# Gather lists and edge positions of a three-layer GNN: one word per edge, and look-ups by matrix products

### What does this kernel compute?

```python
for l in range(3):
    xi = x[src]
    xj = x[dst]
    e = relu((xj - xi) @ thetas[l].T + xi @ phis[l].T)
    agg = segment_max(e, src, num_segments=N)
    agg = where(agg < -1e30, 0.0, agg)
    mu, var = agg.mean(axis=0), agg.var(axis=0)
    x = relu((agg - mu) * rsqrt(var + 1e-5) * gammas[l] + betas[l])
return layernorm(x0 + x)     # x0 is the x that came in
```

### What does the change do?

The word that is sorted holds the source and the place of the edge in the input, in one class in place of three. Histogram and position table are gone. In layer 0 TensorE finds the destination of each edge: it multiplies a one-hot matrix of the row of the place (`hot`, made on VectorE from a broadcast of `place_row`) with a table of destinations, and VectorE picks the column (`pick_dst`), four tiles a group. The position of a destination among the sorted sources is found likewise: ScalarE makes signs (`sides`), TensorE multiplies them (`find`), VectorE picks and adds (`pick`); the pairs of tiles are spread over layer 0, the gap behind it, and layer 1. GpSimd keeps the eight gathers a group in layer 0 and issues four in layer 1. `keep_rows` moves from VectorE to ScalarE, and the order of the work of a group in layer 0 is new on TensorE, VectorE and ScalarE. The splitting of the weights is done between steps of the sort.

```diff
...
-    CLASSES = 3
...
+    PLACE_BITS = 15
...
-        words = [sb(f"words{s}", [P, CLASSES, WC], f32, sorting) for s in range(2)]
...
+        words = [sb(f"words{s}", [P, WC], f32, sorting) for s in range(2)]
...
+                def load_place(g):
+                    if g >= BROAD:
+                        sp.wait_ge(hot_ready, g - BROAD + 1)
+                    sp.dma_start(place_b[:, g % BROAD, :], place_row[g * GE:(g + 1) * GE].partition_broadcast(EPP)).then_inc(place_in[g % BROAD], 16)
+
+                def store_dst(g):
+                    sp.wait_ge(dst_ready, g + 1)
+                    if g >= 2:
+                        sp.wait_ge(*dst_out_of(g - 2))
+                    with nc.allow_non_contiguous_dma(reason="a column of each tile"):
+                        sp.dma_start(dst_row[g * GE:(g + 1) * GE].rearrange("(j p) -> p j", p=P), half_dst[:, G * g:G * g + G]).then_inc(dst_out[g % 2], 16)
+
+                def load_dst(g):
+                    sp.wait_ge(*dst_out_of(g))
+                    if g >= BROAD:
+                        sp.wait_ge(side_ready, g - BROAD + 1)
+                    sp.dma_start(dst_b[:, g % BROAD, :], dst_row[g * GE:(g + 1) * GE].partition_broadcast(P)).then_inc(dst_in[g % BROAD], 16)
...
-                    pool.wait_ge(hist_ready, 1)
-                    for g in range(HG):
-                        if g >= HOTS:
-                            pool.wait_ge(hot_used, g - HOTS + 1)
-                        for j in range(1, G):
-                            t = G * g + j
-                            ins = nc.gpsimd.tensor_scalar(hot_high[:, g % HOTS, j, :], iota_high[0:EPP, :], high_col[:, t:t + 1], None, ALU.is_equal)
-                        ins.then_inc(high_ready, 1)
-
-                def look_up(g):
-                    if g >= ASKED:
-                        pool.wait_ge(pos_in[g % ASKED], 64 * (g // ASKED))
-                        pool.nop(nofuse=True)
-                    for t in range(G * g, G * g + G):
-                        nc.gpsimd.indirect_dma_start(gat_pos[:, t:t + 1], None, position_table[:, :],
-                                                     bass.IndirectOffsetOnAxis(ap=gat_dst[:, t:t + 1], axis=0)).then_inc(pos_in[g % ASKED], 16)
 
...
                             pool.wait_ge(j_turned[0], g - FILLS + 1)
-                            pool.nop(nofuse=True)
+                        pool.nop(nofuse=True)
                         gather(fresh, x, gat_dst, g, j_in)
-                        if g == 0:
-                            pool.wait_ge(src_cols, 1)
-                            pool.nop(nofuse=True)
                         if g >= FILLS:
                             pool.wait_ge(i_turned, g - FILLS + 1)
                             pool.wait_ge(*own_moved_of(0, g - FILLS))
                             pool.nop(nofuse=True)
-                        gather(own, x, gat_src, g, i_in)
+                        if g:
+                            gather(own, x, gat_src, g, i_in)
 
...
-                    if layer == 1:
-                        pool.wait_ge(s_stored, 16)
-                        pool.nop(nofuse=True)
-                        for g in range(LEAD):
-                            look_up(g)
                     for g in (NG - 2, NG - 1):
                         pool.wait_ge(*row_out_of(layer - 1, g))
                     for g in range(NG):
                         if layer == 1:
-                            pool.wait_ge(pos_in[g % ASKED], 64 * (g // ASKED) + 64)
+                            pool.wait_ge(pos_ready, g + 1)
                         if g >= FILLS:
                             pool.wait_ge(j_turned[layer], g - FILLS + 1)
                         pool.nop(nofuse=True)
                         gather(fresh, agg_rows[layer - 1], gat_pos, g, j_in)
-                        if layer == 1:
-                            for ahead in asked_after[g]:
-                                look_up(ahead)
 
...
-                def sort():
-                    act.wait_ge(s_const, 1)
-                    act.wait_ge(hist_ready, 1)
-                    for g in range(HG):
-                        if g >= HOTS:
-                            act.wait_ge(hot_used, g - HOTS + 1)
-
-                        nc.scalar.activation(apart[:, g % 2, :], iota_high[0:EPP, :], ACT.Square, bias=minus_high[:, G * g:G * g + 1]).then_inc(apart_ready, 1)
-                        for j in range(G):
-                            t = G * g + j
-
-                            nc.scalar.activation(hot_low[:, g % HOTS, j, :], iota_low[0:EPP, :], ACT.Sign, bias=half_low[:, t:t + 1])
-                        act.wait_ge(apart_ready, g + 1)
-                        nc.scalar.activation(hot_high[:, g % HOTS, 0, :], apart[:, g % 2, :], ACT.Relu, bias=ones[0:EPP, 0:1], scale=-1.0).then_inc(low_ready, 1)
+                def sides(g):
+
+                    if g == 0:
+                        act.wait_ge(table_ready, 1)
+                    act.wait_ge(*broadcast_in_of(dst_in, g))
+                    if g >= 2:
+                        act.wait_ge(pos_found, G * (g - 1))
+                    nc.scalar.activation(side[:, g % 2, :], dst_b[:, g % BROAD, :], ACT.Sign, bias=row_from[:, 0:1], scale=2.0).then_inc(side_ready, 1)
 
...
+                    def keep_rows(g):
+                        act.wait_ge(row_turned[layer], g + 1)
+                        if g >= 2:
+                            act.wait_ge(*row_out_of(layer, g - 2))
+                        elif not one:
+                            act.wait_ge(*row_out_of(layer - 1, NG - 1 - (NG - 1 - g) % 2))
+                        nc.scalar.copy(rows[:, g % 2, :, :], row_ps[:, :, :]).then_inc(row_ready[layer], 1)
...
+                    if one:
+                        gathered_columns(0)
+                        own_columns(0)
+                        gathered_columns(1)
+                        for g in range(NG):
+                            if g + 1 < NG:
+                                own_columns(g + 1)
+
+                            if (g + 1 - FIRST_PAIR) % 2 == 0 and 0 <= g + 1 - FIRST_PAIR < 2 * FOUND_0:
+                                sides((g + 1 - FIRST_PAIR) // 2)
+                            if g + 2 < NG:
+                                gathered_columns(g + 2)
+                            if g:
+                                keep_rows(g - 1)
+                            activate(g)
+                        keep_rows(NG - 1)
...
+                            if layer == 1 and g % 2 and IN_1 + (g + 1) // 2 < NG:
+                                sides(IN_1 + (g + 1) // 2)
+                            if more and g:
+                                keep_rows(g - 1)
+                            activate(g)
...
-                    def count(g):
-                        pe.wait_ge(low_ready, g + 1)
-                        pe.wait_ge(high_ready, g + 1)
-                        for j in range(G):
-                            for c in range(2):
-                                ins = nc.tensor.matmul(counts[c][:, :], hot_high[:, g % HOTS, j, c * HC:(c + 1) * HC], hot_low[:, g % HOTS, j, :],
-                                                       start=(g == 0 and j == 0), stop=(g == HG - 1 and j == G - 1), skip_group_check=True)
-                        ins.then_inc(hot_used, 1)
...
+                def look_up_dst(g):
+                    pe.wait_ge(hot_ready, g + 1)
+                    for j in range(G):
+                        for s in range(2):
+                            ins = nc.tensor.matmul(row_ps[:, j, 0:EPR], hot[:, g % 2, j * P:(j + 1) * P], dst_table[:, s, :], start=(s == 0), stop=(s == 1))
+                        ins.then_inc(dst_found, 1)
+
+                def find(pair, j):
+
+                    g, tile = pair // 2, 2 * (pair % 2) + j
+                    to, count = pair_ps(pair)
+                    if j == 0:
+                        pe.wait_ge(side_ready, g + 1)
+                    if pair and j == 0:
+                        pe.wait_ge(pos_picked, 3 * pair)
+                    if j == 1 and pair < 2 * FOUND_0:
+                        pe.wait_ge(pos_picked, 3 * pair + 1)
+                    sign = side[:, g % 2, tile * P:(tile + 1) * P]
+                    for s in range(2):
+                        nc.tensor.matmul(to[j], sign, src_table[:, s, :], start=(s == 0), stop=(s == 1))
+                    nc.tensor.matmul(count[:, j:j + 1], sign, half[:, :], start=True, stop=True).then_inc(pos_found, 1)
 
...
+                    def both_products(g, m):
+                        b = g % 2
+                        if m == 0:
+                            pe.wait_ge(j_ready[0], g + 1)
+                            pe.wait_ge(i_ready[0], g + 1)
+                        if KD * g + m >= 3:
+                            pe.wait_ge(scanned[0], KD * g + m - 2)
+                        product(sum_bank(g, m), b, 0, m, True)
+                        product(sum_bank(g, m), b, 1, m, False).then_inc(v_ready[0], 1)
+
...
```

(172 more changed lines are left out.)

588 lines of the change are left out of this document (277 added, 311 removed).

### What does the profiler show before the change?

One profiled execution on the slowest core, in us unless ns is written; L12 is line 12 of the kernel. 1 busy time (PEld: TensorE's weight loads), 2 busy tenths in 40 slices (PEclk: granted clock), 3 DMA queues, 4 the chain that ended last, 5 costly groups with the idle time before them and its releaser, 6 DMA issues. The chain is left out here.

```text
span 2382.3 us, 29881 instructions
## 1 busy us (share of the span) xinstructions
PE 1928.9 (81%) x8736; PEld 1371.8 (58%) x8770; DVE 1762.3 (74%) x4001; ACT 1591.5 (67%) x3327; POOL 1347.8 (57%) x1342
## 2 busy tenths in 40 slices
PE   4773787787785777887877999997899989999874
PEld 2442666666664666776665888885444444444443
DVE  8785666666665677777777999997777777777743
ACT  8970444444443565665665999996888888888864
POOL 9964777777777777777773655550221222112246
PEclk8885999999997899999998999998999999999998
DMA  1005677777774466665665777665999999999983
GB/s 31 1 1 213 226 240 253 260 248 248 256 257 162 156 211 193 201 204 192 213 194 197 233 233 236 229 229 202 409 417 414 412 409 416 405 410 403 406 323 130
DMA packets 206023, 599.88 MB, mean 252 GB/s; under 512 B 36420, under 2 KB 90195, under 8 KB 205478
## 3 DMA queue, kind: packets, MB, share of 16 engines
q1 hardware_dynamic: 152550, 472.25, 53.3%
q0 software_dynamic: 53312, 125.73, 16.3%
HBM read 316.53 MB, written 284.22 MB: 252 GB/s over the span
## 5 line engine op out<-in xcount | busy, mean ns | idle before, releaser
L426 POOL DMA_INDIRECT fresh<-agg_rows,gat_pos x392 | 404.7, 1032 | 219.1 <-issue 109.0
L630 PE MATMUL v_ps<-x_high,w_high 128*128 128x512 f32 x1176 | 481.6, 410 | 0.3 <-DVE x_low L893 0.3
L1095 POOL DMA_INDIRECT out_dram<-slot,put_src x168 | 165.7, 986 | 553.5 <-ACT slot L1213 256.9
L632 PE MATMUL v_ps<-x_high,w_low 128*128 128x512 f32 x1176 | 466.3, 397 | 0.0
L631 PE MATMUL v_ps<-x_low,w_high 128*128 128x512 f32 x1176 | 466.1, 396 | 0.0
L1116 PE MATMUL sum_ps<-xb,ident 128*128 128x512 f32 (+1 forms) x784 | 412.1, 607 | 64.8 <-ACT xb L1213 39.7
L913 DVE TENSOR_TENSOR_SCAN top<-mask,top,v_ps 128x512 f32<-128x512 bf16 x294 | 375.6, 1278 | 87.4 <-PE v_ps L632 76.1
L1213 ACT ACTIVATE xb<-sum_ps,shiftb,rstdb 128x256 f32<-128x256 f32 (+1 forms) x784 | 371.9, 569 | 60.1 <-DVE shiftb L1189 60.1
L500 ACT ACTIVATE x_full<-xt_ps,bn_b,bn_a 128x512 f32<-128x512 f32 x196 | 142.0, 775 | 233.7 <-PE xt_ps L611 233.7
L611 PE MATMUL xt_ps<-ident,fresh 128*128 128x128 f32 x1176 | 167.3, 289 | 145.1 <-DMA fresh<-agg_rows,gat_pos 132.9
L1175 DVE BATCH_NORM_STATS2 bstatsb<-sum_ps 128x6 f32<-128x256 f32 (+1 forms) x784 | 272.6, 417 | 5.7 <-PE sum_ps L1117 2.9
(11 more groups left out here) (198 smaller groups left out, 3256.7 us busy)
## 6 DMA issues: line engine op xcount, KB each, us to landing
xb<-in_x_dram SPq DMA_DIRECT2D x130, 768.0 KB, 10.2
out_dram<-xb SPq DMA_DIRECT2D x130, 768.0 KB, 10.7
agg_cols<-agg SPq DMA_DIRECT2D x147, 512.0 KB, 2.9
agg_rows<-rows SPq DMA_DIRECT2D x98, 512.0 KB, 4.4
own<-agg_cols SPq DMA_DIRECT2D x98, 512.0 KB, 5.5
own_rows<-own SPq DMA_DIRECT2D x49, 512.0 KB, 5.7
own_f<-agg_cols SPq DMA_DIRECT2D x49, 512.0 KB, 10.1
slot<-own_rows SPq DMA_DIRECT2D x42, 512.0 KB, 10.8
```

The costliest lines, as they stand in the source:

```text
L426: nc.gpsimd.indirect_dma_start(to[:, g % FILLS, j, :], None, from_[:, :], bass.IndirectOffsetOnAxis(ap=places[:, t:t + 1], axis=0)).then_i ...
L630: nc.tensor.matmul(to[:, :], w_high[:, s, k, out_m], x_high[:, b, s, k, :], start=(start and k == 0), stop=False)
L632: ins = nc.tensor.matmul(to[:, :], w_low[:, s, k, out_m], x_high[:, b, s, k, :], start=False, stop=((one and s == 1 or not one and s == 0) ...
L1095: nc.gpsimd.indirect_dma_start(out[:, :], bass.IndirectOffsetOnAxis(ap=put_src[:, t:t + 1], axis=0), rows_of(g)[:, j, :], None, bounds_che ...
```

### How long did it take before?

| | before |
|---|---|
| median of three runs | 2383.72 us |
| profiled execution: time, span | 2384.03 us, 2382.3 us |
| VectorE: first network step | 15.34 us |
| VectorE: first `x_low` of layers 0 and 1 | 216.81 us, 763.89 us |
| busy over the span: PE, DVE, ACT, POOL | 1928.9, 1762.3, 1591.5, 1347.8 us |

### Faster or slower?

The edit cost 1.1% of the run time.

The changed kernel takes 2410.22 us (median of eight runs, 2396.58 to 2421.8) against 2384.51 us before (also eight runs). The ratio is 1.0106, with a 95% interval of 1.0086 to 1.0126: about 1% slower. The profiled execution has a span of 2408.1 us, 25.8 us over that of before.

The account below looks back on a forecast made before the run. A chain of stages, bounded by VectorE's sort before layer 0 and by GpSimd in layers 0 and 1. Gains of 90 + 85 less 10 lost make 165 us, so 2220 us, between 2170 and 2275.

Parts of the forecast that it names:

- The sort: Before layer 0, on VectorE: one class in place of three and no DRAM trip start layer 0 about 90 us earlier.
- Layer 0: GpSimd's eight gathers pace a group at about 10.4 us and stay; VectorE's picks are mostly hidden, 10 us lost.
- Layer 1: Without GpSimd's position look-ups a group falls from about 11 to 9 us; 49 groups give back about 85 us.
- The other side: Picks in VectorE's and TensorE's loop: layer 0 loses 3 us a group, layer 1 wins nothing, near 2440 us; slower: 0.04.
- The last stage: The stage that ends the kernel, claimed not to change.

### Why was the prediction wrong?

The forecast was 2220 us, 165 us less; the measured time was 2410 us, 26 us more. The main cause is the store of the destinations found in layer 0: 2 KB a group, written as 512 single values of 4 bytes. The DMA engines filled (share 1.02, from 0.74), and layer 0 grew from 533 to 674 us. With the same 2 KB written as 128 runs of 16 bytes, and all else kept, layer 0 took 518 us and the kernel 2255 us. With these stores alone added to the old kernel, its layer 0 grew by 66 us and its DMA share rose from 0.74 to 1.02.

**The sort: right, and a little small.** The forecast was that one class in place of three, without the trip of the words through DRAM, brings layer 0 forward by 90 us. It came 102 us earlier, and seven steps took 3.67 us where 7.40 us stood; the 0.53 us a step of the forecast was 0.52 us.

**Layer 0: this step failed.** The forecast said that GpSimd's eight gathers pace a group, that they stay, and that the picks on VectorE are nearly hidden, so that 10 us are lost. The part on the engines was right: with the runs of 16 bytes a group takes 10.2 us with every pick in it, at 10.4 us before, and GpSimd's gathers again follow one another with gaps of 0.30 us. What failed is that the sum had no term for the DMA engines. The stretch it read had them 0.74 busy (share times the time of a group), 7.7 us of a group's 10.4 us, and so 2.7 us of room. The change adds a broadcast of places, one of destinations every other group, and the store. By bytes the store is the smallest of them. By the DMA time that it adds, partly in the packets of others, it is far above the load of places: 4.4 to 4.5 us a group, against 0.8 us for the 125 KB of places (13.5 against 12.7 us of DMA time with and without that load). With runs of 16 bytes a group needs 9.0 us of DMA time; the 4.4 us more make 13.4 us, past 10.4 us, and DMA became the pace at 13.3 us a group.

**Layer 1: the old pace was read rightly, the new time a group failed.** The forecast was that without GpSimd's look-ups a group falls from 11 to 9 us and the layer gives back 85 us (by its own figures 49 times 2 us are 98 us). It gave 17 us, 10.6 us a group. GpSimd did stop being the pace: it made 180 issues in 470 us where it had made 339, and TensorE no longer waits for gathered rows. But the 9 us were a sum of work, and left out in what order ScalarE does it. The search writes the bank of PSUM that holds the rows turned back, and needs signs; ScalarE copies the rows and makes the signs behind the activation of a later group, and TensorE stood 43.6 us in 300 us before the search, 25.4 us of it for that copy by the trace. Without the search the layer took 409 us. With the search, and the copy and the signs both moved ahead, it took 436 us, 98 us less than in the old kernel. Moving the copy alone gave nothing, 516 us beside 519 us: TensorE stood less, 34.6 in place of 50.4 us in 300 us, now for the signs, but at a granted clock of 0.93 in place of 1.00 it was busy 17 us longer. By these single runs, about 27 of the 108 us that the search cost are its work and about 80 us this order.

**The other side.** The way to a slower kernel that the forecast named was picks in the loop of VectorE and TensorE: 3 us a group, 147 us, lost in layer 0, nothing won in layer 1, and 2440 us in all. Its numbers nearly came, 141 us lost and 17 us won, but in layer 0 by chance: with the same picks and the stores in longer runs nothing of the 141 us was left. In layer 1 the search did hold TensorE, through ScalarE's order. The last stage changed by 2 us, as forecast, and layer 2 by 2 us.

**What the store hid.** With the store as runs of 16 bytes alone, the kernel took 2255 us, inside the forecast's 2170 to 2275 us. That would have been right in part by luck: layer 1 gave 16 us in place of 85, and the sort and layer 0 together 118 us in place of 80.

### What carries over to other kernels?

Give the DMA engines a line of their own in the sum: share times the time of one iteration is what they need, and what is left is the room. Price a small transfer by its number of separate pieces and not by its bytes, and ask whether another order of the same data makes the pieces longer; here ScalarE could read the other order, at 1.22 us in place of 0.72 us every second group, and the pace of a group did not change for it. When work moves to an engine with a full queue, look at what stands ahead of it there and who waits for it, and move every operation on that chain: moving one of two gave nothing here.

### What did the runs show of the hardware?

- A store of 512 single values of 4 bytes to DRAM, added to each group of the old kernel, raised the DMA time of a group by 4.4 us of all 16 DMA engines. Spread over the values this is 0.14 us of one engine for each (4.4 x 16 / 512), but it is not the time of the small packets alone: 2.8 us of the 4.4 us lie in the queue of the gathers, whose packets took 0.25 us of an engine in place of 0.13 us (share x 300 us x 16 / packets).
- The Trainium skill, "DMA: Bandwidth & Descriptors", section "Specifications", names 512 bytes as the smallest transfer that reaches line rate and says that below it the engine reads, modifies and writes. By that rule the runs of 16 bytes would be slow too. They are, to judge by the numbers here, far cheaper as a whole than the single values, by 4.5 us a group; how the engine handles a single piece no run here shows.
- The queue that issues can be held too. In the changed kernel's timeline of the DMA queue of SyncE, the same store of rows took 7.31 us to issue in one group and 0.43 us in the next; in 300 to 600 us its median was 0.92 us, where it took 0.39 to 0.44 us before the change. A full DMA share alone does not do it: in the old kernel with the stores added the share was 1.02 and the median 0.40 us.

```profile
450.97 7.31 SPq L367 DMA_DIRECT2D agg_rows<-rows  x1
...
464.80 0.43 SPq L367 DMA_DIRECT2D agg_rows<-rows  x1
```

- Where TensorE stood for the signs in every second group, the granted clock in layer 1 (750 to 1050 us) was 0.93, against 1.00 where it stood for the copy and 1.00 with copy and signs both moved. Right after such a wait of 2.46 us the matmuls took 0.63 us and started 0.43 us apart, where they take 0.39 us and start 0.23 us apart, in line with the lower of the clock's two levels (1.2 and 2.4 GHz). Some of the wait's price is thus paid in the work behind it.

```profile
906.13 0.39 PE L689 MATMUL v_ps<-x_low,w_high 128*128 128x512 f32 x1
906.35 0.39 PE L690 MATMUL v_ps<-x_high,w_low 128*128 128x512 f32 x1
909.20 0.58 PE L660 MATMUL row_ps<-src_table,side 128*128 128x256 f16 x2 [2.46 <-ACT side L498]
...
911.10 0.63 PE L690 MATMUL v_ps<-x_high,w_low 128*128 128x512 f32 x1
911.53 0.63 PE L688 MATMUL v_ps<-x_high,w_high 128*128 128x512 f32 x1
```

- With DMA full, times scattered more: the unchanged layer 0 took 674 us in one execution and 655 us in another, and the eight runs span 25 us, where the eight runs before the change span 12 us and the four with the runs of 16 bytes 7 us.
